# Second mixture of experts: every other batch sparse, its token-expert pairs placed by expert in 31 blocks after the gathers; the other batches dense over two steps

## The chip, the cores and the metric

The kernel runs on one core of a Trainium2 chip. The metric is the device time of one execution in microseconds; less is better. The kernel before took 5938.79 us (median of three executions, 5938.62 to 5942.21). Everything is float32, apart from small bfloat16 tables of inverse counts.

## The reference, cut to what matters

Four layers work on x of 6250 nodes by 256 features: a graph layer, a mixture of experts (one routing decision for all tokens), a relational graph layer with 8 edge types, and a second mixture of experts with routing per token. Each adds its result to x.

```python
# relational graph layer: 200,000 edges, sorted by dst
seg  = dst * 8 + edge_type
mean = (segment_sum(x[src], seg) / max(count, 1)).reshape(n, 8, 256)
x    = x + relu(einsum('nri,rio->no', mean, W) + x @ W_root + bias)

# second mixture of experts: 8 experts, 256 -> 512 -> 256, top 2 per token
q     = layernorm(x)
probs = softmax(q @ gate_w + gate_b)
top2_vals, top2_idx = top_k(probs, 2)
cw    = zeros.at[token, top2_idx].add(top2_vals)       # 6 of 8 gates are zero
for e in range(8):
    acc += cw[:, e] * (gelu(q @ W1[e] + b1[e]) @ W2[e] + b2[e])
x     = x + acc
```

## The kernel before, in words

The nodes are 50 tiles of 128 rows (6400 with padding), in 25 batches of two tiles (256 tokens). The edges are 392 groups of 512, in 49 turns of 8 groups. Since edges are sorted by destination, the turns that a batch needs are known once the input is; a table `turns` in the kernel holds them, and every engine reads it (`turns_of_step`): two turns for most batches, none to three for the others.

**Gathers.** POOL (`pool_gather`, the DMA at line 211) fetches the source rows of a group with four indirect DMAs of 128 rows of 1 KB each into one of 8 ring slots of G. It waits until DVE has added the group that used the slot before (`added`) and until ACT has copied the slot's indices (`idx`, line 228). In the second layer the table is `table1`, made by the middle part of the kernel: the rows times the weights of each edge type.

**A group** in the second graph layer: DVE compares edge types (TT, line 269); PE picks each edge's inverse count by a small product (line 315); DVE builds from it the scaled one-hot matrix S (lines 246 and 256); PE multiplies S by the gathered rows (line 321: four products, 8 records, as a float32 product leaves two); DVE adds the result to `acc` (line 275). S and the banks are double buffered. A group that spans two tiles takes the path once more for the second tile.

**A step** of the last part (`step(b)`, run for b = 0 to 24 and once without sums) takes the turns of batch b and puts between their groups the expert work of batch b-1, in the order written in the dictionaries `early` (first turn) and `late` (second turn). Their keys say before which group's product a unit stands. Units are `hidden(b, e)` (line 776: 8 products, 16 records, gelu on ACT, line 600) and `output(b, e)` (line 787: 16 records; DVE multiplies by the gate and adds, line 1193), `make_gates`, the transposition of the gates (line 795) and the gated biases (line 801). A third turn has no units; where a turn is missing, its units run alone. At the end of a step: `hidden(7)`, `output(6)`; then DVE normalises batch b (`norm`, with the square root on ACT, line 607), PE transposes q (line 664), ACT copies qT, PE forms the logits (line 813), `output(7)` follows and ACT stores batch b-1. SP loads the rows of x (`load_x2`) into the buffer that q uses. All eight experts' weights lie in SBUF (`wx`), loaded once at the start of this part. Every batch goes through all 8 experts, and the gates zero what isn't chosen.

The order is the program's: each engine follows its own stream and waits on semaphores that count up.

Of the kernel before, what the change touches and what calls it, by code (L numbers as in the profile page):

```python
# [5 lines left out]
P = 128  # L6
# [21 lines left out]
PAD_NODE = N  # L28
CAPACITY = float(-(-N * 5 // (4 * NE)))
# [9 lines left out]
def gnn_ffn_two_layers(nc, x, src, dst, typ, wgt, dst_flat, typ_flat, W_gnn0, Wr, br, W1_0, b1_0, W2_0, b2_0,  # L39
# [3 lines left out]
    x2_dram = nc.dram_tensor("x2_dram", (NP, D), F32, kind="Internal").ap()  # L43
    range_dram = nc.dram_tensor("range_dram", (NG, 2), I32, kind="Internal").ap()
# [5 lines left out]
    with ctx:  # L50
# [98 lines left out]
        with ExitStack() as last:  # L149
            G1 = sb("G1", [P, RINGS[1], 4, D], F32, last)  # L150
            S1 = sb("S1", [P, 3, 4, P], F32, last)
            typ_rows = sb("typ_rows", [3 * R, TYPE_RING, GE], I32, last)
            TT = sb("TT", [3 * R, 2, 4, P], BF16, last)
            q = sb("q", [P, 2, D], F32, last)
            x2in = q
            qT = sb("qT", [P, KD, TOK], F32, last)
# [12 lines left out]
            mv3 = sb("mv3", [P, 2, 2], F32, last)  # L169

# [15 lines left out]
            "pool_passed").split()}  # L186
        x_in = [sem(f"x_in{c}") for c in range(CHUNKS)]
        y_out = [sem(f"y_out{r}") for r in range(4)]
        rows_in = [sem(f"rows_in{k}") for k in range(TYPE_RING)]
        gathered = [[sem(f"gathered{layer}_{k}") for k in range(RINGS[layer])] for layer in range(2)]  # L190
        seg = [{n: sem(f"{n}{layer}") for n in "idx scaled S mm added Sx mmx W Wx TT".split()} for layer in range(2)]
# [200 lines left out]
        range_regs_dve = [nc.vector.alloc_register(f"range_dve{n}") for n in range(2 * RINGS[0])]  # L392
        range_regs_pe = [nc.tensor.alloc_register(f"range_pe{n}") for n in range(2 * RINGS[0])]
# [35 lines left out]

        @block.sync  # L430
        def _(sp):
# [80 lines left out]
            def load_x2(b):  # L512

                sp.wait_ge(s["qT_ps"], b + 1)
# [6 lines left out]
            sp.wait_ge(s["o_out"], 16 * NB)  # L521

        @block.scalar
        def _(act):
# [69 lines left out]
            def hidden(b, e):  # L594
                for u in range(2):

                    act.wait_ge(s["u1_ps"], b * (2 * NE) + (2 * e + u + 1))
# [11 lines left out]
            def transposed(b):  # L609

                act.wait_ge(s["qT_ps"], b + 2)
                nc.scalar.copy(qT[:, :, :].rearrange("p k t -> p (k t)"), bank[7][:, :]).then_inc(s["qT_sb"], 1)
# [6 lines left out]
            def store(b):  # L619

                act.wait_ge(s["o_ready"], b + 1)
                act.dma_start(tiles_of(out)[:, bass.ds(b * 2, 2), :], acc[:, bass.ds(b * 2, 2), 0:D]).then_inc(s["o_out"], 16)

            def step(b, sums=True, experts=True):
                def h(e):
                    return lambda: hidden(b - 1, e)

                early = {0: [h(0), h(1)], 2: [h(2)], 5: [h(3)], 7: [h(4)]}
                late = {0: [h(5)], 3: [h(6)]}
                if not experts:  # L630
                    turns_of_step(act, b, lambda i, units: act_turn(act, 1, i))
                elif sums:
                    turns_of_step(act, b, lambda i, units: act_turn(act, 1, i, units), early, late)
                else:
                    alone(early)
                    alone(late)
                if experts:
                    hidden(b - 1, NE - 1)
                if sums:
                    spread(b)  # L640
                    transposed(b)
                    exps(b)
                if experts:
                    store(b - 1)

            steps(act, step)

        @block.tensor
        def _(pe):

            pe.sem_inc(s["qT_ps"], 1)
# [117 lines left out]
            def hidden(b, e):  # L769
                for u in range(2):  # L770

                    pe.wait_ge(s["u1_sb"], b * (2 * NE) + (2 * e + u + 1))
# [7 lines left out]
            def output(b, e):  # L780

                pe.wait_ge(s["u1_sb"], b * (2 * NE) + (2 * e + 4))

                pe.wait_ge(s["u2_sb"], b * NE + (e + 1))
# [6 lines left out]
            def transpose_gates(b):  # L791

                pe.wait_ge(s["cw_ready"], b + 1)
# [4 lines left out]
            def gated_biases(b):  # L798
                pe.wait_ge(s["cwT_sb"], b + 1)
# [9 lines left out]
            def logit_products(b):  # L809
                pe.wait_ge(s["qT_sb"], b + 1)  # L810
                for t in range(2):
                    for k in range(KD):
                        mm = pe.matmul(bank[7][:, t * NE:(t + 1) * NE], qT[:, k, t * P:(t + 1) * P],
# [3 lines left out]
            def step(b, sums=True, experts=True):  # L817
                def h(e):
                    return lambda: hidden(b - 1, e)

                def y(e):
                    return lambda: output(b - 1, e)
# [4 lines left out]
                if not experts:  # L827
                    turns_of_step(pe, b, lambda i, units: pe_turn(pe, 1, i))
                elif sums:
                    turns_of_step(pe, b, lambda i, units: pe_turn(pe, 1, i, units), early, late)  # L830
                else:
                    alone(early)
                    alone(late)
                if experts:
                    hidden(b - 1, NE - 1)
                    output(b - 1, NE - 2)
                if sums:
                    transpose_q(b)
                    logit_products(b)
                if experts:  # L840
                    output(b - 1, NE - 1)

            steps(pe, step, lambda: pe.wait_ge(s["experts_in"], 16 * 2 * NE))

        @block.vector
        def _(dve):
# [262 lines left out]
            def read_logits(b):  # L1109
# [3 lines left out]
                dve.wait_ge(s["lg_ps"], b + 1)  # L1113
# [8 lines left out]
            def make_gates(b):  # L1122
# [9 lines left out]
                for n in range(2):  # L1132
# [4 lines left out]
                    v.tensor_tensor(gs[:, 2, :, :], gs[:, 1, :, :], over_experts(gcol[:, 0, :]), ALU.is_equal)  # L1137
                    dve.drain()
# [7 lines left out]
                    v.scalar_tensor_tensor(out=gs[:, 1, :, :], in0=gs[:, 3 + n, :, :], scalar=-4.0, in1=gs[:, 1, :, :],  # L1146
                                           op0=ALU.mult, op1=ALU.add)
# [4 lines left out]
            def norm(b):  # L1152
# [16 lines left out]
                dve.drain()  # L1169
                for t in range(2):  # L1170
# [4 lines left out]
            def gates_copied(b):  # L1175
                dve.wait_ge(s["cwT_ps"], b + 1)
# [3 lines left out]
            def start_output(b):  # L1180

                dve.wait_ge(s["bias_ps"], b + 1)
                batch = bass.ds(b * 2, 2)
# [3 lines left out]
            def add_expert(b, e):  # L1187
                dve.drain()

                dve.wait_ge(s["u2_ps"], b * NE + (e + 1))  # L1190
                for t in range(2):
                    rows = acc[:, bass.ds(b * 2 + t, 1), 0:D].rearrange("p a d -> p (a d)")
# [4 lines left out]
            def step(b, sums=True, experts=True):  # L1197
                def y(e):
                    return lambda: add_expert(b - 1, e)


                early = {0: [lambda: make_gates(b - 1)], 2: [lambda: gates_copied(b - 1)],
                         3: [lambda: start_output(b - 1), y(0)], 5: [y(1)], 7: [y(2)]}
                late = {0: [y(3)], 3: [y(4)], 6: [y(5)]}
                if not experts:
                    turns_of_step(dve, b, lambda i, units: dve_turn(dve, 1, i))
                elif sums:
                    turns_of_step(dve, b, lambda i, units: dve_turn(dve, 1, i, units), early, late)
                else:
                    alone(early)  # L1210
                    alone(late)
                if sums:
                    norm(b)
                if experts:
                    add_expert(b - 1, NE - 2)
                if sums:
                    read_logits(b)
                if experts:
                    add_expert(b - 1, NE - 1)
                    dve.drain().then_inc(s["o_ready"], 1)  # L1220

            steps(dve, step)

# [58 lines left out]
```

## Time and profile before

| | |
|---|---|
| median of 3 executions | 5938.79 us |
| the profiled execution | 5940.0 us (span of its records: 5940.0 us) |
| PE busy | 4598.7 us, 77% |
| POOL busy | 3086.8 us, 52% |
| DVE busy | 2353.9 us, 40% |
| ACT busy | 1654.3 us, 28% |
| first layer's gathers and products | about 60 to 2150 us |
| middle part (first experts, table1) | about 2150 to 2945 us |
| second layer's gathers | 2947.0 to 5768.7 us |

A PE record is one pass of a product; its length in the profile holds its wait in the pipeline too, so that two neighbours overlap, and the time from one start to the next is what counts. DMA-issuing and branch instructions are not counted as busy; time at a branch appears as idle with the releaser "issue". Gathers are recorded as POOL instructions. [...]

### The profile page before, as it was taken

To read this page: it belongs to the slowest core of one execution; us is meant where nothing else is said; L and a number is where in the kernel's file an instruction comes from. 1 tells how busy PE (TensorE), PEld (TensorE's weight loads), DVE (VectorE), ACT (ScalarE), POOL (GpSimd) and SP (SyncE) were. 2 spreads that over 40 slices of the span, in tenths; PEclk is the share of its full clock that TensorE was granted. 3 is DMA by queue.
4 is the path that set the end of the run, shared out by engine and by line. 5 is a ranking of instruction groups with operands and counts; after the bars stand their busy time and mean duration, and the time that the engine had idled before them with its cause. 6 is when DMAs were issued, how large, how long until landed. Compare 5 with 4: busy or idle time off the path is not lost.

```text
span 5940.0 us, 78093 instructions
## 1 busy us (share of the span) xinstructions
PE 4598.7 (77%) x18810; PEld 3470.3 (58%) x18811; DVE 2353.9 (40%) x7015; ACT 1654.3 (28%) x3984; POOL 3086.8 (52%) x3206
## 2 busy tenths in 40 slices
PE   3565565655556579999878899888988898898888
PEld 2444444444444446666567777676767676776767
DVE  5333333333333332222254444444444444344342
ACT  2444344444444322222211211111111111211212
POOL 5777777777777700000175455546555455356440
PEclk8878888787877889999989999999999999999999
DMA  5333333333333321221343233323323232233230
GB/s 177 102 102 102 102 102 102 102 100 102 101 102 102 102 67 69 76 76 70 126 134 91 76 89 89 87 78 96 88 84 88 73 89 82 64 88 98 72 77 9
DMA packets 241919, 540.12 MB, mean 91 GB/s; under 512 B 62481, under 2 KB 102555, under 8 KB 241380
## 3 DMA queue, kind: packets, MB, share of 16 engines
q0 software_dynamic: 150528, 411.24, 24.4%
q1 hardware_dynamic: 77652, 107.15, 5.4%
q10 hardware_dynamic: 13200, 14.94, 0.8%
q8 instruction: 289, 4.73, 0.3%
q14 instruction: 250, 2.05, 0.1%
HBM read 461.00 MB, written 72.09 MB: 90 GB/s over the span
## 4 chain that ended last, share of the span: by engine, by line
PE 58%; POOL 17%; issue 11%; DVE 6%; DVEq 4%; DMA 2%; ACT 2%; POOLq 0%; ACTq 0%; SPq 0%
POOL G L211 17%; PE bank L321 17%; PE bank L776 13%; PE bank L787 11%; PE bank L745 6%; PE bank L729 3%; PE bank L718 3%; PE bank L315 2%; DVE S L256 2%; DMA G<-table,idx_slot 2%; PE bank L676 1%; PE bank L664 1%; PE bank L751 1%; DVEq L195 1%; DVE acc L275 1%
## 5 line engine op out<-in xcount | busy, mean ns | idle before, releaser
L211 POOL DMA_INDIRECT G<-table,idx_slot x3136 | 3039.0, 969 | 1845.4 <-issue 952.5
L321 PE MATMUL bank<-G,S 128*128 128x264 f32 (+1 forms) x7040 | 2031.0, 441 | 951.4 <-DVE S L250 437.7
L321 PEld LDWEIGHTS bank<-G,S 128*128 128x128 f32 x7040 | 1461.1, 217 | 1406.5 <-issue 970.1
L776 PE MATMUL bank<-qT,wx 128*128 128x256 f32 x3200 | 816.4, 414 | 150.2 <-issue 149.7
L600 ACT ACTIVATE qh<-bank,b1e 128x256 f32<-128x256 f32 x800 | 335.1, 470 | 2020.7 <-PE bank L776 2020.7
L275 DVE TENSOR_TENSOR acc<-acc,bank 128x264 f32 (+1 forms) x880 | 374.2, 425 | 1220.9 <-PE bank L321 1132.7
L776 PEld LDWEIGHTS bank<-qT,wx 128*128 128x128 f32 x3200 | 659.6, 209 | 272.5 <-issue 166.0
L787 PE MATMUL bank<-wx,qh 128*128 128x256 f32 x3200 | 738.2, 384 | 25.8 <-issue 20.8
L256 DVE SCALAR_TENSOR_TENSOR S<-iota,rel_node,bank 128x128 f32<-128x128 f32 x1760 | 496.0, 343 | 479.3 <-PE bank L315 449.4
L787 PEld LDWEIGHTS bank<-wx,qh 128*128 128x128 f32 x3200 | 610.8, 193 | 119.3 <-issue 30.0
L231 ACT ACTIVATE G<-G,w_e 128x256 f32<-128x256 f32 x1568 | 666.6, 496 | 0.0
L424 POOL TENSOR_TENSOR ln_rs<-ln_ve,minus_half 128x2 f32<-128x2 f32 x50 | 34.8, 696 | 805.1 <-DVE ln_ve L1063 805.1
L745 PE MATMUL bank<-Wrel,hnT 128*128 128x512 f32 x800 | 351.6, 593 | 0.7 <-ACT hnT L572 0.7
L250 DVE TENSOR_TENSOR S<-iota,rel_node 128x512 f32<-128x512 f32 x440 | 305.3, 694 | 32.8
L228 ACT COPY idx_slot<-src_i 128x4 int32 x392 | 74.5, 190 | 834.3 <-DMA G<-table,idx_slot 833.7
L269 DVE TENSOR_SCALAR TT<-typ_rows,lane 24x512 bf16<-24x512 int32 x392 | 188.4, 490 | 258.5 <-issue 253.2
L246 DVE TENSOR_SCALAR rel_node<-dst_f,tile_base 128x4 f32 x880 | 212.3, 241 | 186.7 <-issue 186.7
L1193 DVE SCALAR_TENSOR_TENSOR acc<-bank,cwS,acc 128x256 f32 (+1 forms) x400 | 175.2, 480 | 205.0 <-PE bank L787 178.9
L745 PEld LDWEIGHTS bank<-Wrel,hnT 128*128 128x128 f32 x800 | 152.2, 190 | 170.6 <-issue 167.2
L578 ACT COPY Y<-bank 128x512 f32<-128x512 f32 x200 | 117.1, 586 | 425.6 <-PE bank L745 425.6
L315 PE MATMUL bank<-invT,TT 24*128 x1760 | 175.4, 220 | 63.0 <-DVE TT L269 63.0
L315 PEld LDWEIGHTS bank<-invT,TT 24*128 24x128 bf16 x1760 | 101.2, 94 | 208.1 <-issue 204.2
(172 smaller groups left out, 2288.9 us busy)
## 6 DMA issues: line engine op xcount, KB each, us to landing
table<-Y SPq DMA_DIRECT2D x200, 256.0 KB, 2.0
G<-table,idx_slot POOLq DMA_INDIRECT x3136, 2.8
typ_rows<-in_typ_flat SPq DMA_DIRECT2D x392, 48.0 KB
wx<-in_W ACTq DMA_DIRECT2D x16, 512.0 KB, 13.9
wx<-in_x SPq DMA_DIRECT2D x5, 1280.0 KB, 13.4
table<-acc SPq DMA_DIRECT2D x5, 1280.0 KB, 7.0
x_dram<-wx SPq DMA_DIRECT2D x25, 256.0 KB, 2.2
q<-x_dram SPq DMA_DIRECT2D x25, 256.0 KB
```

The lines of the kernel that those rows point to most:

```text
L211: pool.indirect_dma_start(G[:, k, j, 0:D], None, table[:, :], bass.IndirectOffsetOnAxis(ap=idx_slot[:, k, j:j + 1], axis=0),).then_inc(gat ...
L231: last = nc.scalar.activation(G0[:, k, j, 0:D], G0[:, k, j, 0:D], ACT.Copy, scale=w_e[:, bass.ds(g * 4 + j, 1)])
L246: nc.vector.tensor_scalar(rel_node[:, :], dst_f[:, bass.ds(g * 4, 4)], tile_base[:, bass.ds(t, 1)], None, ALU.subtract)
L250: return nc.vector.tensor_tensor(S[:, slot, :, :], iota[:, :].unsqueeze(1).to_broadcast([P, 4, P]), rel_node[:, :].unsqueeze(2).to_broadca ...
L256: last = nc.vector.scalar_tensor_tensor(out=S[:, slot, j, :], in0=iota[:, :], scalar=rel_node[:, j:j + 1], in1=ps[:, j * P:(j + 1) * P], o ...
L275: return nc.vector.tensor_tensor(rows, rows, ps[:, 0:width], ALU.add)
L315: last = pe.matmul(ps[:, j * P:(j + 1) * P], TT[:, slot, j, :], invT[:, bass.ds(t * P, P)], start=True, stop=True)
L321: last = pe.matmul(ps[:, 0:width], S[:, slot, j, :], G[:, k, j, 0:width], start=(j == 0), stop=(j == 3))
L600: gelu = nc.scalar.activation(qh[:, e % 2, f, :], bank[4 + u][:, v * TOK:(v + 1) * TOK], ACT.Gelu, bias=b1e[:, e, f:f + 1])
L745: mm = pe.matmul(bank[4 + r % 2][:, :], hnT[:, k, t * P:(t + 1) * P], Wrel[:, k, r * 2 * D:(r + 1) * 2 * D], start=(k == 0), stop=(k == KD ...
L776: mm = pe.matmul(bank[4 + u][:, v * TOK:(v + 1) * TOK], W1e[:, e, k, f * P:(f + 1) * P], qT[:, k, :], start=(k == 0), stop=(k == KD - 1))
L787: mm = pe.matmul(bank[6][:, t * D:(t + 1) * D], qh[:, e % 2, f, t * P:(t + 1) * P], W2e[:, e, f, :], start=(f == 0), stop=(f == KF - 1))
```

## The change

Of the 25 batches the 12 odd ones (batches 1, 3, ..., 23) become sparse; the 13 even ones stay dense. The loop's body now holds two steps: `step(2j+1, j, half=0)` and `step(2j+2, j, half=1)`. The dense batch 2j is spread over both, experts 0 to 3 in the first half and 4 to 7 in the second. The dense batch 24 runs alone behind the loop.

For a sparse batch the step still makes norm, logits and the two chosen experts; it keeps the two gates (in `var_eps`), the two one-hot rows (in spare columns of `acc`), mean and deviation. q's transposition of a sparse batch is written over q. SP's `load_x2` therefore waits for the logits of the batch before, not for the transposition.

Behind the loop DVE counts the pairs per expert with two small products on PE (`tri`, `ones`), gives each expert whole blocks of 256 rows, 31 blocks in all (24 tiles x 2 pairs x 128 / 256 + 7), and derives each pair's row (`place`) and each block's expert (`blk_e`). POOL scatters the normalised rows to `xbuf` in DRAM (48 indirect DMAs), which SP cleared at the start of the kernel. For each block SP loads the rows, the expert's W1 (512 KB, from DRAM) and b2 (3 buffers each); PE transposes, multiplies by W1 and by W2 (in SBUF, addressed by a register); ACT copies and does gelu; DVE adds b2; POOL stores the block to `ybuf`. When all are stored, POOL gathers the two rows of each token (48 indirect DMAs), DVE multiplies by the gates and adds, and SP stores the batch. These buffers lie in G1, S1 and typ_rows, which are free by then.

```diff
+PAIRS = NB // 2
+ST = 2 * PAIRS
+BLK = 2 * P
+NBLK = ST * 2 * P // BLK + NE - 1
+XR = 3
+YGR = 8
...
-            step(0, experts=False)
+            step(0)
             weights_in()
-            with eng.Fori(1, NB) as b:
-                step(b)
-            step(NB, sums=False)
+            with eng.Fori(0, PAIRS) as j:
+                step(j * 2 + 1, j, half=0)
+                step(j * 2 + 2, j, half=1)
...
# PE, step
-                early = {-1: [h(0)], 0: [h(1)], 1: [y(0)], 2: [lambda: transpose_gates(b - 1), h(2)],
-                         3: [lambda: gated_biases(b - 1)], 4: [y(1)], 5: [h(3)], 6: [y(2)], 7: [h(4)]}
-                late = {-1: [y(3)], 0: [h(5)], 2: [y(4)], 3: [h(6)], 5: [y(5)]}
...
+                elif half == 0:
+                    turns_of_step(pe, b, lambda i, units: pe_turn(pe, 1, i, units),
+                                  {-1: [h(0)], 1: [h(1)], 2: [lambda: transpose_gates(d)], 4: [lambda: gated_biases(d)],
+                                   5: [y(0)], 7: [h(2)]},
+                                  {1: [y(1)], 3: [h(3)]})
+                    output(d, 2)
                 else:
+                    turns_of_step(pe, b, lambda i, units: pe_turn(pe, 1, i, units),
+                                  {-1: [h(4)], 1: [h(5)], 3: [y(4)], 5: [h(6)], 7: [y(5)]}, {1: [h(7)]})
+                    output(d, 6)
+                transpose_q(b)
+                logit_products(b, sparse_qT if half == 0 else qT)
+                if half is not None:
+                    output(d, 3 if half == 0 else 7)
...
# PE, behind the loop
+            pe.wait_ge(s["pairs_ready"], 1)
+            pe.matmul(bank[2][:, 0:ST * NE], tri, oh12.rearrange("p s e -> p (s e)"), start=True, stop=True)
+            pe.matmul(bank[2][:, ST * NE:2 * ST * NE], ones[:, :], oh12.rearrange("p s e -> p (s e)"),
+                      start=True, stop=True).then_inc(s["rank_ps"], 1)
+            hidden(PAIRS, 0)
+            hidden(PAIRS, 1)
+            transpose_gates(PAIRS)
+            gated_biases(PAIRS)
+            for e in range(NE):
+                output(PAIRS, e)
+                if e + 2 < NE:
+                    hidden(PAIRS, e + 2)
...
+            block_rows(0)
+            for j in range(NBLK):
+                if j + 1 < NBLK:
+                    block_rows(j + 1)
+                block_hidden(j)
+                if j >= 1:
+                    block_output(j - 1)
+            block_output(NBLK - 1)
...
# POOL, behind the gathers
+            pool.wait_ge(s["xbuf_clear"], 16)
+            pool.wait_ge(s["place_ready"], 1)
+            for t in range(ST):
+                pool.wait_ge(s["rows_ready"], t + 1)
+                for n in range(2):
+                    pool.indirect_dma_start(
+                        xbuf[:, :], bass.IndirectOffsetOnAxis(ap=place[:, n, t:t + 1], axis=0), qst[:, t % 4, :], None,
+                    ).then_inc(sent[t % 4], 16)
+            for j in range(NBLK):
+                pool.wait_ge(s["v2_sb"], j + 1)
+                pool.dma_start(tiles_of(ybuf)[:, 2 * j:2 * j + 2, :],
+                               ys[:, j % XR, :].rearrange("p (t d) -> p t d", t=2)).then_inc(y_blk_out[j % XR], 16)
+            for k in range(XR):
+                pool.wait_ge(y_blk_out[k], 16 * len(range(k, NBLK, XR)))
+            for t in range(ST):
+                if t >= YGR:
+                    pool.wait_ge(s["s_ready"], (t - YGR) // 2 + 1)
+                for n in range(2):
+                    pool.indirect_dma_start(
+                        yg[:, t % YGR, n, :], None, ybuf[:, :],
+                        bass.IndirectOffsetOnAxis(ap=place[:, n, t:t + 1], axis=0),
+                    ).then_inc(y_back[t % YGR], 16)
...
# SP
+            sp.dma_start(xbuf.rearrange("(a p) d -> a p d", p=P),
+                         x[NP - P:NP, :].unsqueeze(0).to_broadcast([2 * NBLK, P, D])).then_inc(s["xbuf_clear"], 16)
...
+            for j in range(XR):
+                load_weights(j)
+            for k in range(4):
+                sp.wait_ge(sent[k], 32 * (ST // 4))
+            for j in range(XR):
+                load_rows(j)
+            for j in range(XR, NBLK):
+                load_rows(j)
+                load_weights(j)
...
# DVE, the rows for the scatters
+            for t in range(4):
+                rows_to_send(t)
+            make_gates(2 * PAIRS, PAIRS)
+            gates_copied(PAIRS)
+            start_output(PAIRS)
+            for e in range(NE):
+                add_expert(PAIRS, e)
+                for t in range(4 + e * (ST - 4) // NE, 4 + (e + 1) * (ST - 4) // NE):
+                    rows_to_send(t)
+            dve.drain().then_inc(s["o_ready"], 1)
```

## Rows read from the trace of the kernel before

**Rows 1.** The page's chain (shares of the span) and its costliest groups

```profile
PE 58%; POOL 17%; issue 11%; DVE 6%; DVEq 4%; DMA 2%; ACT 2%; POOLq 0%; ACTq 0%; SPq 0%
...
L211 POOL DMA_INDIRECT G<-table,idx_slot x3136 | 3039.0, 969 | 1845.4 <-issue 952.5
...
L776 PE MATMUL bank<-qT,wx 128*128 128x256 f32 x3200 | 816.4, 414 | 150.2 <-issue 149.7
L787 PE MATMUL bank<-wx,qh 128*128 128x256 f32 x3200 | 738.2, 384 | 25.8 <-issue 20.8
```

**Rows 2.** Busy time by stretch; columns as in the header line; last clock, DMA share, GB/s

```profile
core 0: us, PE busy (x) PEld busy (x) DVE busy (x) ACT busy (x) POOL busy (x), PEclk, DMA share, GB/s
150.00:2150.00 2000.00, 1175.87 (x3770) 839.32 (x3770) 732.78 (x1968) 832.36 (x2045) 1474.07 (x1499) 0.80 0.35 101
...
3046.00:5800.00 2754.00, 2435.78 (x11347) 1942.74 (x11347) 1242.11 (x4007) 517.74 (x1298) 1421.08 (x1490) 0.94 0.30 84
...
4077.00:4112.00 35.00, 24.98 (x110) 17.84 (x111) 19.38 (x63) 2.06 (x5) 25.08 (x26) 0.85 0.41 117
```

**Rows 3.** PE in order of time: start, duration, line; transpositions of q, two pairs

```profile
4836.02 0.66 PE L664 MATMUL bank<-ident,q 128*128 128x128 f32 x4
4955.82 0.66 PE L664 MATMUL bank<-ident,q 128*128 128x128 f32 x4 [0.21 <-DVEq L1173]
...
5798.13 0.66 PE L664 MATMUL bank<-ident,q 128*128 128x128 f32 x4
5868.12 0.66 PE L664 MATMUL bank<-ident,q 128*128 128x128 f32 x4
```

**Rows 4.** PE in order of time, the step from 4836 to 4956

```profile
4846.22 6.14 PE L776 MATMUL bank<-qT,wx 128*128 128x256 f32 x16 [4.25 <-issue]
...
4899.15 3.62 PE L787 MATMUL bank<-wx,qh 128*128 128x256 f32 x16
...
4946.81 5.35 PE L776 MATMUL bank<-qT,wx 128*128 128x256 f32 x16 [2.77 <-issue]
```

**Rows 5.** PE in order of time, a turn without units (4077 to 4112)

```profile
4079.94 1.03 PE L315 MATMUL bank<-invT,TT 24*128 x8 [3.00 <-DVE TT L269]
4082.06 3.78 PE L321 MATMUL bank<-G,S 128*128 128x256 f32 x8 [1.10 <-DVE S L256]
...
4098.99 1.99 PE L321 MATMUL bank<-G,S 128*128 128x256 f32 x8
...
4101.71 1.99 PE L321 MATMUL bank<-G,S 128*128 128x256 f32 x8 [0.41 <-DVE S L256]
```

**Rows 6.** Second layer's gathers: durations ns min/median/max; one in order of time

```profile
L211 POOL DMA_INDIRECT G<-table,idx_slot x1568: 940/946/1454, 2947.0 to 5768.7; - x196
...
2949.58 0.95 POOL L211 DMA_INDIRECT G<-table,idx_slot  x1 [0.30 <-issue]
```

**Rows 7.** DVE and ACT in order of time at a step's end

```profile
4947.87 0.69 DVE L1157 SCALAR_TENSOR_TENSOR acc<-acc,q 128x512 f32 x1 [3.25 <-issue]
...
4949.79 0.17 DVE L1166 TENSOR_SCALAR sd<-mv 128x2 f32<-128x2 f32 x1
...
4953.05 1.28 ACT L607 ACT_TABLE_LOAD   x1
```

**Rows 8.** DMA: a stretch (columns as rows 2); issues, KB, us to landing

```profile
2960.00:2970.00 10.00, 3.35 (x14) 2.58 (x15) 2.23 (x7) 0.00 (x0) 7.56 (x9) 0.50 1.06 354
...
wx<-in_W ACTq DMA_DIRECT2D x16, 512.0 KB, 13.9
...
G<-table,idx_slot POOLq DMA_INDIRECT x43, 5.9
...
out_dram<-acc ACTq DMA_DIRECT2D x25, 256.0 KB, 3.0
```

**Rows 9.** PE in order of time, the last dense expert units

```profile
5924.57 3.62 PE L776 MATMUL bank<-qT,wx 128*128 128x256 f32 x16
...
5928.02 3.62 PE L787 MATMUL bank<-wx,qh 128*128 128x256 f32 x16
```

More of the change, by code:

```diff
@@ L617, in exps, with store @@
                 nc.scalar.activation(gs[:, 1, :, :], gs[:, 0, :, :], ACT.Exp).then_inc(s["exp_out"], 1)
[L619 to L624, printed above, removed]
+            def store(d):
+                act.wait_ge(s["o_ready"], d + 1)
+                act.dma_start(tiles_of(out)[:, bass.ds(d * 4, 2), :], acc[:, bass.ds(d * 4, 2), 0:D]).then_inc(s["o_out"], 16)
@@ L625, in h, with step @@
+            def step(b, d=None, half=None):
                 def h(e):
[L626 to L630, printed above, removed]
+                    return lambda: hidden(d, e)
+                if half is None:
                     turns_of_step(act, b, lambda i, units: act_turn(act, 1, i))
-                elif sums:
-                    turns_of_step(act, b, lambda i, units: act_turn(act, 1, i, units), early, late)
-                else:
-                    alone(early)
-                    alone(late)
@@ L637, in step @@
[L637 to L644, printed above, removed]
-            steps(act, step)
+                elif half == 0:
+                    turns_of_step(act, b, lambda i, units: act_turn(act, 1, i, units),
+                                  {0: [h(0)], 2: [h(1)]}, {0: [h(2)], 4: [h(3)]})
+                else:
+                    turns_of_step(act, b, lambda i, units: act_turn(act, 1, i, units),
+                                  {0: [h(4)], 2: [h(5)], 6: [h(6)]}, {2: [h(7)]})
@@ new lines, in step, with block_rows @@
+                spread(b)
+                transposed(b, sparse_qT if half == 0 else qT)
+                exps(b)
+                if half == 1:
+                    store(d)
+            steps(act, step)
+            for e in range(NE):
+                hidden(PAIRS, e)
+            store(PAIRS)
+            def block_rows(j):
+                act.wait_ge(s["blk_x_ps"], j + 1)
+                nc.scalar.copy(xT[:, j % 2, :, :].rearrange("p k c -> p (k c)"), bank[j % 2][:, :]
+                               ).then_inc(s["blk_x_sb"], 1)
@@ L807, in transpose_q, with logit_products @@
                 transposes(bank[7], q, s["qT_ps"])
[L809 removed]
+            def logit_products(b, rows):
                 pe.wait_ge(s["qT_sb"], b + 1)
@@ L1195, in add_expert, with step @@
                 fma.then_inc(s["u2_sb"], 1)
-            def step(b, sums=True, experts=True):
+            def step(b, d=None, half=None):
                 def y(e):
[L1199 to L1205, printed above, removed]
+                    return lambda: add_expert(d, e)
+                if half is None:
@@ L1220, in step @@
+                norm(b, keep=half == 0)
+                if half is not None:
+                    add_expert(d, 2 if half == 0 else 6)
+                read_logits(b)
+                if half is not None:
+                    add_expert(d, 3 if half == 0 else 7)
+                if half == 1:
                     dve.drain().then_inc(s["o_ready"], 1)
             steps(dve, step)
+            pairs = acc[:, 0:4 * PAIRS, D:GW].rearrange("p (j a) e -> p j a e", a=4)
+            first, second = pairs[:, :, 2:4, :], pairs[:, :, 0:2, :]
@@ new lines, in _ @@
+            dve.drain()
+            v.scalar_tensor_tensor(out=cum[:, a, :, :], in0=over_tiles(cumblk[:, 2, :]), scalar=float(BLK),
+                                   in1=cum[:, a, :, :], op0=ALU.mult, op1=ALU.add)
+            v.tensor_reduce(ends_f, ends, AX.X, ALU.add)
+            dve.drain()
+            v.memset(blk_e[:, NBLK:], 0)
+            v.tensor_scalar(blk_e[:, 0:NBLK], ends_f, float(NE - 1), None, ALU.min)
+            for n, chosen_pair in enumerate((first, second)):
+                dve.drain()
+                v.tensor_tensor(by_pair(cum[:, 1 - a, :, :]), by_pair(cum[:, a, :, :]), chosen_pair, ALU.mult)
+                dve.drain()
+                v.tensor_reduce(place_f[:, n, :], cum[:, 1 - a, :, :], AX.X, ALU.add)
```

293 lines of the change are left out of this document (231 added, 62 removed).

## The prediction

> **What bounds the kernel now.** I read the page's chain and groups first, then busy time by stretch, then the single steps. PE holds 58% of the chain, and its two expert lines hold the largest share of its work: 3,200 records each for L776 and L787 [rows 1]; a float32 product leaves two records, so one expert's hidden half or output half is 16 records. In the second layer (3046 to 5800 us) PE is busy 2,436 of 2,754 us at a granted clock of 0.94, while POOL issues gathers for 1,421 us only; in the first layer, which has no experts between its groups, PE is busy 59% and POOL 74% [rows 2]. One gather occupies POOL for 0.95 us and the next starts 1.25 us after it [rows 6]: 32 gathers, one turn, take 40 us.
>
> A step is read from one transposition of q to the next: 4836.02 to 4955.82, 119.8 us [rows 3]. I counted all of them that way: 18 steps of 115.6 to 124.9 us with two turns, three of 146 to 150 with three, two of 94 and 95 with one, and the last one of 70.0 with none [rows 3]. POOL needs 80 us for two turns, so PE sets the step, and POOL waits for freed ring slots.
>
> [...]
>
> **What the change removes.** Twelve of 25 batches leave the dense loop; a dense batch spreads its 16 units over two steps, so every step issues 8 instead of 16. A unit at full clock takes 3.45 us from its start to the next (5924.57 to 5928.02) [rows 9]. PE alone would give 8 x 3.45 = 27.6 us per step. It will not give all of it, because these units now cover DVE's part of each group (one-hot matrix, add, types), and fewer of them stand between groups. What a turn costs with none is shown at 4077 to 4112: 35 us; groups follow each other at about 2.7 us (4098.99 to 4101.71) instead of the 2.25 us that PE needs, after 3.0 us of idling at the start of the turn and products of 3.78 us at a fallen clock (0.85 over the turn) [rows 2, 5].
>
> By parts, for a two-turn step of the first half:
> - start: 16.3 us, unchanged.
> - turn one: four units less, -13.8; h(1) moves behind the first group, so that group waits for its one-hot matrix, and groups 3, 5 and 7 run at DVE's pace: +3.3. 36.4 us.
> - turn two: two units (one before the second group, one before the fourth) instead of five. The bare turn's 34.7 us, plus 6.9, minus some 4.5 us of its waits that they cover: 37.
> - end: the last gelu of h(7) no longer stands before the square root. sd is ready at 4949.79, and the root's table load started only at 4953.05, behind two gelu pairs [rows 7]; then table, root, reciprocal, q: 9.0 us instead of 11.8, although a unit is gone.
> Sum 98.7; the second half likewise 98. I take 21 us saved per two-turn step of the possible 27.6 (bounds: 17, where every removed unit exposes 1.3 us, and 27.6). Three-turn steps save 19, since their last unit ran without a pause before it; the one-turn steps and the last step save 26 each, as their late units stand alone.
> 18 x 21 + 3 x 19 + 3 x 26 = 513 us. The last transposition, now at 5868.12 [rows 3], comes at 5355. A step of 98 us is above POOL's 80, so gathers stay hidden.
>
> The two copies added to each sparse make_gates, the two in norm, and SP's later x2 load (after the logits, not after the transposition) lie beside PE work and have a whole step: nothing.
>
> The clearing of xbuf (8.1 MB, on SP, at the first layer's start) runs beside gathers. The like is the 8.4 MB of expert weights from 2944 on: 354 GB/s in all, gathers landing 5.9 us after issue beside it, POOL still issuing at its rate [rows 8]. I take 3 us (0 to 20). [...] Nobody waits for it until 5350, so the sum would be the same within those 20 us.
>
> **What the change adds behind the last step** (us from the last transposition, T):
> - T+7 the last add; about 36 small DVE operations order the pairs, at 0.17 (128x2) to 0.69 us (128x512) [rows 7] and 0.08 between them, with the two rank products between: place_ready at T+20.
> - The last dense batch waits for its gates, which come after the ordering and four rows: T+29. Then 14 units of 3.45: T+78. Before it ended at about T+63.
> - POOL's 48 scatters start at T+20. No row shows a scatter; the nearest is the gather, 1.25 us [rows 6], as the same 128 rows of 1 KB go the other way: 60 us, and the last rows come from DVE only with the last expert. Issued T+82, landed T+86 (bounds: 0.95 and 2.5 us each, the latter +60).
> - First block in: load 3 us, transposition, copy: T+90.
> - 31 blocks. PE: transpositions 0.55, hidden 3.45, output 3.45 = 7.45 us; the three loads with the store are 1,152 KB, 3.3 us at the 354 GB/s of [rows 8]; ACT 5 operations, about 2.8 us; DVE one. So PE bounds: 231 us, plus 4 for the first and last handover: T+325. Bounds of a block: 7.2 and 9 us (-8, +48).
> - The last y stored by POOL, 3 us as the output store lands in 3.0 [rows 8]: T+328. 48 gathers at 1.25 = 60, the last landing 2.8, two multiply-adds, the store 3.4: T+396.
> The new waits stand at the ends of their queues: behind SP's wait for the scatters are all row loads of the blocks, for which PE waits (the T+86 term); behind POOL's wait for all y stores are the last gathers (T+328); the waits for place_ready on PE and ACT pass at T+20, long before their blocks.
>
> The profiled execution lasted 5940.0 us, 1 us over the median of 5938.8. 5355 + 3 + 396 = 5754, minus 1, rounded: **5750 us**, 3.2% faster. 71.9 us after T became 396, so 324 of the 513 are given back.
>
> [...] The gathers of the second layer, beside DVE's TENSOR_SCALARs of every group, took 940/946/1454 ns [rows 6], so the worst meeting cost 0.5 us. [...]
>
> **Rivals.**
> 1. *The removed units come out at full price.* DVE's lead is enough to hide the one-hot work behind the eight units left. For it: most bare groups in the dense turns show no wait, and the ring is full at each turn. Against it: the bare turn [rows 5]. 27.6 for 26 us or so per step: 24 x 27 = 650 saved, last transposition at 5218, total **5615**. If POOL's 80 us bound the steps it would be lower still, but PE work alone is 92.
> 2. *The clock falls over the thinner steps* (the slower side). The first layer, whose PE waits for gathers, was granted 0.80, the dense steps 0.94 [rows 2]. A step then has 71 us of full-clock work (18 group products at 2.25, 8 units at 3.45, 3 for the rest); at 0.80 instead of 0.94 spread over it, that is 13 us more per step, 24 x 13 = 312: **6060**, slower than before. It decides from 8 us per step. Against it: the bare turn, thinner than any new one, still had 0.85, and its later products ran at full clock. [...]
> 3. *Blocks run at a dearer pace*: expert index in a register for every output product, loads late by a block, DVE's add or POOL's store. For it: nothing like this loop is in the trace, and POOL's plain store is unseen. At 9.5 us a block, and scatters and last gathers at 1.8 us: +64 + 50 = **5865**.
>
> **How the numbers follow.** Forecast as worked (within 60 us) 0.50; rival 1 0.22; rival 3 0.21; rival 2 or anything else that is slower 0.06; 0.01 for no change. Range 5590 to 5870: it holds the forecast, rival 1 and most of rival 3. One measurement tells 0.2% (12 us) from nothing. Faster 0.93, same 0.01, slower 0.06.
>
> **What would show it.** Two-turn steps 97 to 100 us between transpositions (rival 1: 92; rival 2: above 107 with a clock near 0.8); POOL's gaps before gathers still ended by DVE's add; last transposition near 5355; scatters at 1.25 us each; L-lines of the blocks with 7.5 us from block to block and no PE wait for a DMA; some 400 us behind the last transposition. The prediction is wrong if steps fall under 93 or rise over 104, if a block takes over 9 us, or if the layer becomes bound by its gathers.

## The result, and the profile after

The changed kernel took 5861.99 us (median of 4 executions, 5851.69 to 5875.57) beside 5940.5 us for the kernel before (median of 4): ratio 0.9869, 95% interval 0.9853 to 0.9886, 1.3% faster. Forecast were 3.2% (5750 us). The time lies inside the range of 5590 to 5870 us, but the gain is 78 us where some 190 were forecast.

The walk from transposition to transposition says at once where to look. The two rows below from PE's timeline of the changed kernel are the first and the last transposition of q (start, duration, line), as in [rows 3].

```profile
3139.56 1.12 PE L798 MATMUL bank<-ident,q 128*128 128x128 f32 x4 [4.94 <-DVEq L1376]
...
5456.80 0.66 PE L798 MATMUL bank<-ident,q 128*128 128x128 f32 x4 [1.74 <-DVEq L1376]
```

The kernel before has the same first row here:

```profile
3040.03 1.11 PE L664 MATMUL bank<-ident,q 128*128 128x128 f32 x4 [4.98 <-DVEq L1173]
```

That cuts the execution into three, which add up to the difference of the two profiled spans (5859.3 - 5940.0 = -80.7 us):

| part | before | after | difference | forecast |
|---|---|---|---|---|
| start to the first transposition of q | 3040.0 | 3139.6 | +99.5 | +3 |
| 24 steps | 2828.1 | 2317.2 | -510.9 | -513 |
| behind the last transposition | 71.9 | 402.5 | +330.6 | +324 |

The steps and the tail came near the forecast. The missing 100 us were lost ahead of the second layer's steps. There the change adds the clearing of xbuf; experiment 1 tests whether it alone is the cause (theory A) or some other edit is. Busy time of 60 to 260 us, before and after (columns as in [rows 2]):

```profile
60.00:260.00 200.00, 112.10 (x344) 80.53 (x344) 78.75 (x182) 81.41 (x203) 152.62 (x155) 0.80 0.35 101
```

```profile
60.00:260.00 200.00, 49.90 (x156) 35.42 (x156) 38.20 (x73) 33.97 (x85) 76.72 (x78) 0.79 0.26 90
```

POOL issued 78 gathers instead of 155. It was not slower at issuing; it waited. PE's timeline of the changed kernel, beginning with PE's first product, has one group every 30 us, where POOL's rate (a gather every 1.25 us, four in a group) would give one every 5:

```profile
97.95 3.88 PE L363 MATMUL bank<-G,S 128*128 128x264 f32 x8 [97.95 <-ACT G L273]
126.95 3.74 PE L363 MATMUL bank<-G,S 128*128 128x264 f32 x8 [25.12 <-ACT G L273]
157.20 3.88 PE L363 MATMUL bank<-G,S 128*128 128x264 f32 x8 [26.50 <-ACT G L273]
187.46 3.88 PE L363 MATMUL bank<-G,S 128*128 128x264 f32 x8 [26.38 <-ACT G L273]
```

Each group is released by ACT's scaling, ACT waits for the gather (27 to 28 us each time), and POOL waits for slots: its waits in that stretch (who waited for whom, us in total, times, longest):

```profile
POOL G L253 <- DVE acc L317: 99.9, 5, 25.6
```

The DMA view of the stretch names what was in the way. The clearing is the whole of q1 (packets, MB, share of 16 engines), and where it runs and hardly any gathered row gets through, the second row shows 54 GB/s:

```profile
GB/s 98 148 148 134 146 145 147 148 112 146 56 54 54 56 77 123 56 54 54 56 79 123 56 54 54 30 66 135 54 54 49 49 79 93 107 89 105 105 105 105
...
q1 hardware_dynamic: 122, 7.86, 9.1%
...
G<-table,idx_slot POOLq DMA_INDIRECT x78, 3.7
```

122 packets of 7.86 MB: 64 KB each. The clearing is issued at 51.1 us and its last packets fall between 210 and 215 us, so it takes some 160 us. In the stretch 100 to 140 us, its own line reads:

```profile
q1 hardware_dynamic: 32, 2.10, 12.1%
```

12.1% of 16 engines is the whole time of 1.9 engines, hence "two engines" in what follows. The 3.7 us above are a median of landings that were seen; the longest landing of a gather in the whole run was 124.7 us, and 7.2 us in the kernel before (changed kernel first, then before):

```profile
DMA to landing us min/median/max: 2.6/2.8/124.7
```

```profile
DMA to landing us min/median/max: 2.6/2.8/7.2
```

### The profile page after: what moved, and what is told of

Same layout as the page of the kernel before. It is cut to its first block, busy times and chain, and to the rows that moved or that the text cites. A ratio compares the mean times of both kernels' runs of the same rounds, so it can differ in the third digit from the quotient of the medians.

```text
span 5859.3 us, 73822 instructions
## 1 busy us (share of the span) xinstructions
PE 4204.4 (72%) x16786; PEld 3118.6 (53%) x16787; DVE 2326.9 (40%) x6962; ACT 1548.8 (26%) x3741; POOL 3202.1 (55%) x3333
## 4 chain that ended last, share of the span: by engine, by line
PE 45%; POOL 18%; issue 13%; DVE 10%; DVEq 7%; DMA 3%; ACT 2%; another core or an unknown queue 2%; ACTq 1%; POOLq 0%; SPq 0%
POOL G L253 17%; PE bank L363 15%; PE bank L879 6%; PE bank L921 5%; PE bank L910 5%; DVE S L298 4%; PE bank L852 3%; PE bank L863 3%; DMA G<-table,idx_slot 2%; PE bank L1009 2%; PE bank L1024 2%; DVEq L237 1%; PE bank L357 1%; DVE TT L311 1%
## 5 line engine op out<-in xcount | busy, mean ns | idle before, releaser
L363 PE MATMUL bank<-G,S 128*128 128x264 f32 (+1 forms) x7040 | 2099.3, 453 | 1136.5 <-ACT G L273 552.6
L363 PEld LDWEIGHTS bank<-G,S 128*128 128x128 f32 x7040 | 1500.0, 223 | 1623.3 <-issue 1182.7
L714 ACT ACTIVATE qh<-bank,b1e 128x256 f32<-128x256 f32 x416 | 174.5, 471 | 1263.4 <-PE bank L910 1263.4
L921 PE MATMUL bank<-wx,qh 128*128 128x256 f32 x1664 | 424.2, 413 | 66.8 <-issue 64.6
L910 PE MATMUL bank<-qT,wx 128*128 128x256 f32 x1664 | 411.0, 404 | 56.4 <-issue 55.4
L921 PEld LDWEIGHTS bank<-wx,qh 128*128 128x128 f32 x1664 | 344.1, 209 | 129.9 <-issue 76.0
L910 PEld LDWEIGHTS bank<-qT,wx 128*128 128x128 f32 x1664 | 340.2, 206 | 119.1 <-issue 65.9
L311 DVE TENSOR_SCALAR TT<-shared,lane 24x512 bf16<-24x512 int32 x392 | 192.0, 499 | 220.9 <-issue 211.6
L852 PE MATMUL bank<-h0T,wx 128*128 128x256 f32 x800 | 182.7, 387 | 16.9 <-ACT h0T L673 16.9
```

The costliest lines, as they stand in the source:

```text
L311: return nc.vector.tensor_scalar(TT[:, k % 2, :, :].rearrange("p j e -> p (j e)"), typ_rows[:, k % TYPE_RING, :], lane8[0:3 * R, :], None, ...
L363: last = pe.matmul(ps[:, 0:width], S[:, slot, j, :], G[:, k, j, 0:width], start=(j == 0), stop=(j == 3))
L852: mm = pe.matmul(bank[1 + u % 2][:, v * TOK:(v + 1) * TOK], Wsel1[:, n, k, f * P:(f + 1) * P], h0T[:, k, :], start=(k == 0), stop=(k == KD ...
L910: mm = pe.matmul(bank[4 + u][:, v * TOK:(v + 1) * TOK], W1e[:, e, k, f * P:(f + 1) * P], qT[:, k, :], start=(k == 0), stop=(k == KD - 1))
L921: mm = pe.matmul(bank[6][:, t * D:(t + 1) * D], qh[:, e % 2, f, t * P:(t + 1) * P], W2e[:, e, f, :], start=(f == 0), stop=(f == KF - 1))
```

## The experiments

**1. The clearing alone, in the kernel before.**

```diff
...
+            sp.dma_start(xbuf.rearrange("(a p) d -> a p d", p=P),
+                         x[NP - P:NP, :].unsqueeze(0).to_broadcast([62, P, D])).then_inc(s["xbuf_clear"], 16)
...
+            sp.wait_ge(s["xbuf_clear"], 16)      # at the very end
             sp.wait_ge(s["o_out"], 16 * NB)
```

> The kernel before, with nothing but the clearing of xbuf added (8.1 MB from DRAM to DRAM, same place on SP, same access pattern, waited for only at the end). [...] Rival B, that the delay comes from other edits (buffers shared, semaphores, longer program): under 5945 us.

6044.39 us against 5941.09 of the kernel before: ratio 1.0173 (1.0156 to 1.019), +103 us. The first transposition of q comes at 3136.2 us instead of 3040.0, so 96 us of it are lost ahead of the second layer's steps. POOL's waits in 60 to 260 us are those of the changed kernel (99.9 us there):

```profile
POOL G L212 <- DVE acc L276: 101.0, 5, 25.6
```

The rival, some other edit of the change, is out: one DMA brings the whole loss.

**2. The same bytes over 16 engines in 1 KB pieces** (in the changed kernel, as all that follow; experiments 5 to 9 also have this edit, and it is not shown again).

```diff
-            sp.dma_start(xbuf.rearrange("(a p) d -> a p d", p=P),
-                         x[NP - P:NP, :].unsqueeze(0).to_broadcast([2 * NBLK, P, D])).then_inc(s["xbuf_clear"], 16)
+            sp.dma_start(xbuf.rearrange("(a p) d -> p a d", p=P),
+                         x[NP - P:NP, :].unsqueeze(1).to_broadcast([P, 2 * NBLK, D])).then_inc(s["xbuf_clear"], 16)
```

> The changed kernel with the clearing written with the partition outermost: 128 rows x 62 blocks of 1 KB, so that the slowest dimension is 128 and 16 engines share it in 1 KB pieces. Theory A (few engines, large packets): the gathers interleave with it, at most 15 us are lost, total 5760 to 5780 us, 1.4 to 1.7% under the changed kernel. Rival C (it is the 16 MB read and written beside the gathers that cost, whatever their form): the first layer stays 60 us or more behind, total over 5820 us.

5770.37 us, ratio 0.9708 (0.969 to 0.9727). The clearing lands 36.7 us after its issue (between 60 and 84 us its queue takes 80.8% of 16 engines, the time of 12.9, in packets of 1 KB, 6244 for 6.39 MB, and with the 25.5% of the gathers' queue all 16 are busy), and POOL's gathers in the stretch are back to 155. The first transposition of q comes at 3035.6 us:

```profile
60.00:260.00 200.00, 116.19 (x352) 82.13 (x352) 79.75 (x186) 81.54 (x203) 152.60 (x155) 0.78 0.45 135
...
xbuf<-in_x SPq DMA_DIRECT2D x1, 7936.0 KB, 36.7
```

The rival that the bytes themselves cost is out.

**3. Two engines, but 512-byte pieces** (as two transfers of half rows; POOL waits for both).

```diff
...
-            sp.dma_start(xbuf.rearrange("(a p) d -> a p d", p=P),
-                         x[NP - P:NP, :].unsqueeze(0).to_broadcast([2 * NBLK, P, D])).then_inc(s["xbuf_clear"], 16)
+            for c in range(2):
+                sp.dma_start(xbuf.rearrange("(a p) d -> a p d", p=P)[:, :, c * P:(c + 1) * P],
+                             x[NP - P:NP, c * P:(c + 1) * P].unsqueeze(0).to_broadcast([2 * NBLK, P, P])
+                             ).then_inc(s["xbuf_clear"], 16)
```

> The changed kernel with the clearing as two transfers of half rows (512 B pieces), slowest dimension still 62, so still two engines. If the size of the packets is what holds the gathers up, the loss goes nearly away (5760 to 5800 us) although the clearing takes longer; if it is that two engines carry it, the gathers have to share those two with twice the number of pieces and the loss stays or grows (5850 us or more). I expect something between, nearer the first: 5800.

5763.2 us, ratio 0.9702 (0.9682 to 0.9721): no loss. My guess of something between was wrong; with small pieces the loss is gone. The clearing was still running at 260 us and ended between 300 and 305, and POOL did not notice (152.19 us busy, 155 gathers). The longest landing of a gather was 7.0 us. The second line is the clearing's own from 100 to 200 us, 1.7 engines' worth of time:

```profile
60.00:260.00 200.00, 112.73 (x336) 80.42 (x336) 77.31 (x178) 79.72 (x198) 152.19 (x155) 0.77 0.45 134
...
q1 hardware_dynamic: 6403, 3.28, 10.8%
```

**4. 64 tiles instead of 62, large pieces.**

```diff
-    xbuf = nc.dram_tensor("xbuf", (NBLK * BLK, D), F32, kind="Internal").ap()
+    xbuf = nc.dram_tensor("xbuf", (64 * P, D), F32, kind="Internal").ap()
...
-                         x[NP - P:NP, :].unsqueeze(0).to_broadcast([2 * NBLK, P, D])).then_inc(s["xbuf_clear"], 16)
+                         x[NP - P:NP, :].unsqueeze(0).to_broadcast([64, P, D])).then_inc(s["xbuf_clear"], 16)
```

> The changed kernel with xbuf 64 instead of 62 tiles long, nothing else: 3% more bytes, still 64 KB packets, but 64 divides by 16. If the number of engines decides, the clearing is over in some 25 to 40 us and the loss is that long at most: 5780 to 5800 us. If packet size alone decides, the loss stays at 100 us (5860).

5769.77 us, ratio 0.9713 (0.9693 to 0.9732): 3% more bytes, 92 us less. The clearing lands in 33.6 us, and the longest landing of a gather was 18.3 us, which the ring of 8 slots (40 us at POOL's rate) covers. So large pieces do no harm when they are over quickly, and two engines do none when their pieces are small. The loss takes both: 64 KB packets, and on so few engines that they last 160 us. How many engines carry the clearing is measured by the share of its queue: with 62 tiles the time of 1.9 of 16 for some 160 us, with 64 the time of 12.5 between 60 and 84 us (78.1%) and of 15.0 from 62 to 75 us (93.9%), where 62 packets carry 4.06 MB, 65.5 KB each. In what way the packets hold a gather up no run shows; the engines are not told apart in these profiles.

**5. Two more units in each step's second turn**, to price a unit at a place where groups stand bare. `again` is the eight float32 products of a hidden unit once more, with their result dropped.

```diff
-                                  {1: [y(1)], 3: [h(3)]})
+                                  {1: [y(1)], 3: [h(3)], 5: [again], 7: [again]})
...
-                                  ..., 7: [y(5)]}, {1: [h(7)]})
+                                  ..., 7: [y(5)]}, {1: [h(7)], 5: [again], 7: [again]})
```

> The kernel with the clearing spread over 16 engines (5770 us), plus two further hidden units (8 float32 products each, result dropped) before the sixth and the eighth group of every step's second turn, 21 to 22 of 24 steps with such a turn and the rest in a row. Theory (the sparse steps expose DVE's part of the groups that no unit precedes): a unit there costs 3.45 us of PE less the waits of the groups behind it, 0.4 to 0.9 each, so about 2.4 us: 48 x 2.4 = 115 us, total 5885. Rival (units come and go at full price, 3.45 us): 48 x 3.45 = 166 us, total 5936.

5883.95 us, ratio 0.9898 (0.9883 to 0.9913). Against experiment 2 that is 0.0190 of 5941 us = 113 us, 2.35 us for each of 48 units (the two intervals leave about 0.3 us). Full price (3.45) is out. In the two profiled executions the 24 steps differ by 121 us, 2.5 us for each unit. The added unit is L960; the group behind it finds its one-hot matrix ready:

```profile
3319.41 1.99 PE L363 MATMUL bank<-G,S 128*128 128x256 f32 x8
3321.24 3.62 PE L960 MATMUL bank<-qT,wx 128*128 128x256 f32 x16
3324.79 0.39 PE L357 MATMUL bank<-invT,TT 24*128 x4
3325.12 1.99 PE L363 MATMUL bank<-G,S 128*128 128x256 f32 x8
```

**6. A unit ahead of the second turn's first group.**

```diff
# PE, half 0 and half 1 (DVE's and ACT's dictionaries follow)
-                                  {1: [y(1)], 3: [h(3)]})
+                                  {-1: [y(1)], 1: [h(3)]})
...
-                                  {-1: [h(4)], 1: [h(5)], 3: [y(4)], 5: [h(6)], 7: [y(5)]}, {1: [h(7)]})
+                                  {-1: [h(4)], 1: [h(5)], 3: [y(4)], 5: [h(6)]}, {-1: [y(5)], 1: [h(7)]})
```

> The kernel with the clearing spread over 16 engines (5770 us), with output(1) and output(5) put ahead of the second turn's first group, where PE now idles 4.5 to 5.5 us, and hidden(3) and hidden(7) before its second group; the same units. Theory (part of the 21 instead of 27.6 us per step is this uncovered turn start with the fallen clock behind it): 2 to 3.5 us less per step, total 5690 to 5720. Rival (the units only change places, and their old place covered as much): 5760 to 5775.

5678.84 us, ratio 0.9551 (0.9537 to 0.9566): 93 us under experiment 2, 3.9 us per step, a little more than expected. The 24 steps of the two profiled executions (2326.5 and 2247.0 us) give 3.3 us per step. Experiment 2's turn start, then this one's. In the first PE idles 4.45 us and its next group product takes 3.78 us, at a granted clock of 0.50 (1.00 being full speed); in the second a unit of 3.72 us stands there after 1.38 us, and the next group product takes 1.99 us, at 1.00:

```profile
3283.08 1.03 PE L357 MATMUL bank<-invT,TT 24*128 x8 [4.45 <-DVE TT L311]
3285.25 3.78 PE L363 MATMUL bank<-G,S 128*128 128x256 f32 x8 [1.13 <-DVE S L298]
3288.82 3.90 PE L921 MATMUL bank<-wx,qh 128*128 128x256 f32 x16
```

```profile
3278.87 3.72 PE L921 MATMUL bank<-wx,qh 128*128 128x256 f32 x16 [1.38 <-issue]
3282.52 0.61 PE L357 MATMUL bank<-invT,TT 24*128 x8
3284.20 1.99 PE L363 MATMUL bank<-G,S 128*128 128x256 f32 x8 [1.07 <-DVE S L298]
```

**7. No units in the steps** (one execution only; the expert sums of batches 0, 2, ..., 22 are left out).

```diff
-                                  {-1: [h(0)], 1: [h(1)], 2: [lambda: transpose_gates(d)], 4: [lambda: gated_biases(d)],
-                                   5: [y(0)], 7: [h(2)]},
-                                  {1: [y(1)], 3: [h(3)]})
-                    output(d, 2)
+                                  {2: [lambda: transpose_gates(d)], 4: [lambda: gated_biases(d)]}, {})
```

> The kernel with the clearing spread over 16 engines, without any hidden and output unit in the steps (the dense batches' expert sums of the first twelve are left out); gates, norm and logits stay. If units are worth their full 3.45 us, a two-turn step falls from 97.5 to 70 and POOL's 80 us become the bound; if DVE's part shows, as I predicted from the one turn without units in the trace before, it falls to 83 to 88 us and the gathers still don't bind it. Total 5770 - 24 x 12 = 5480 against 5770 - 24 x 17.5 = 5350 us.

5496.35 us, near the 5480 of the theory and far from the rival's 5350. Two-turn steps last 82 to 96 us (first ones 84.8, 82.1 and 86.2), 87 on average, against 70 by the rival. POOL's 80 us are near, so the length of the steps alone doesn't tell what paces them. PE's waits do: in this stretch nearly all are for DVE, a few for ACT, and none is for a gather. The stretch of its steps, and PE's two longest waits in it:

```profile
3121.00:5098.00 1977.00, 1209.89 (x5191) 858.50 (x5192) 1032.37 (x3519) 145.39 (x475) 1372.85 (x1425) 0.78 0.39 110
...
PE bank L357 <- DVE TT L311: 299.6, 84, 9.6
PE bank L363 <- DVE S L298: 252.9, 320, 2.8
```

The granted clock is 0.78, as low as in the first layer (0.80), and yet the step is near the 83 to 88 us that the bare turn of [rows 5] promised, for that turn had a slow product too (3.78 us, at a granted clock of 0.50).

**8. W1 loaded for three blocks only** (28 loads of 512 KB left out, so later blocks use another expert's W1).

```diff
-                if j >= XR:
-                    sp.wait_ge(s["v1_ps"], 2 * (j - XR) + 2)
-                sp.dma_start(W1s[:, j % XR, :, :], W1_1[bass.ds(e, 1), :, :].rearrange("a (k p) f -> p (a k) f", p=P)
-                             ).then_inc(w1_blk_in[j % XR], 16)
+                if j < XR:
+                    sp.dma_start(W1s[:, j % XR, :, :], W1_1[bass.ds(e, 1), :, :].rearrange("a (k p) f -> p (a k) f", p=P)
+                                 ).then_inc(w1_blk_in[j % XR], 16)
...
-                pe.wait_ge(w1_blk_in[j % XR], 16 * (j // XR + 1))
+                pe.wait_ge(w1_blk_in[j % XR], 16)
```

> The kernel with the clearing spread over 16 engines, with only the first three blocks' W1 loaded (28 loads of 512 KB left out; the later blocks multiply by the wrong expert's W1). Theory (the block loop is bound by PE, 7.35 us a block, and three buffers hide the loads): 5765 to 5775 us, block pace the same. Rival (the blocks of 8 us and more are late loads): 5755 us or less, no block above 7.4.

5768.63 us, ratio 0.9709 (0.9691 to 0.9727), the same as with all loads. PE bounds the block loop. Four of its blocks still last 7.6 to 8.2 us, so the rare long blocks are no late W1 loads. The trace names another load: in three of the four PE waits 0.3 to 0.65 us for the block's rows from xbuf, as here. Why these rows come late no run shows.

```profile
5482.89 0.60 PE L797 MATMUL bank<-ident,G 128*128 128x128 f32 x4
5491.04 0.66 PE L797 MATMUL bank<-ident,G 128*128 128x128 f32 x4 [0.65 <-DMA G<-xbuf]
```

**9. All together**, with DVE sending three more rows before the last dense batch's first expert.

```diff
             make_gates(2 * PAIRS, PAIRS)
+            rows_to_send(4)
             gates_copied(PAIRS)
+            rows_to_send(5)
             start_output(PAIRS)
+            rows_to_send(6)
...
```

> All together: clearing over 16 engines, the units ahead of the second turn's first group, and DVE sending three more rows to POOL before the last dense batch's first expert, so that the scatters' pauses (some 10 us in sum) close. Expected: 45 to 80 us from the order, 6 to 9 us from the rows: 5685 to 5715 us, 4.0 to 4.3% under the kernel before. If the scatters are late for another reason, the row part shows nothing.

5671.01 us (5 executions), ratio 0.9542 (0.9529 to 0.9555): 4.6% under the kernel before, the best here, and below the 5685 to 5715 expected, as experiment 6 had gained more than expected. The scatters, first to last start, took 62.3 us instead of 69.2 in the changed kernel. POOL's waits for rows behind the first scatter fell from 10.0 to 2.9 us in all (89.3 and 74.0 with the wait for the ordering, 79.3 and 71.1). The whole is 8 us under experiment 6, which the intervals don't tell apart; in the traces the scatters are 6 us shorter than experiment 6's too (62.3 against 68.6). Scatters of the changed kernel, then of this one (durations ns min/median/max, first and last start):

```profile
L489 POOL DMA_INDIRECT xbuf<-G,shared x48: 965/971/1104, 5479.8 to 5549.0; - x48
```

```profile
L489 POOL DMA_INDIRECT xbuf<-G,shared x48: 967/971/1109, 5289.1 to 5351.4; - x48
```

## Why the prediction was wrong, point by point

**The step that failed: the clearing of xbuf.** The prediction took "3 us (0 to 20)" and it was 99.5. Two things went wrong there. The likeness was false: the 8.4 MB of weights in [rows 8] go to 128 partitions, with all 16 engines busy (share 1.06), in small pieces (4969 packets for 6.63 MB of them, 1.3 KB on average), and the gathers still land after 5.9 us; I compared bytes where the form decided. And of a clearing that takes long I asked only who waits for it. Nobody does before the scatters. What the runs showed in its place is a term of 100 us: the gathers beside the clearing land so late that the 8 ring slots run out and POOL waits 99.9 us for a free slot; over many engines (5769.77 us) or with small packets (5763.2 us) the term is gone. Why they land late beside those packets no run shows: no view here tells the engines apart. With 99.5 in place of 3, the sum is 5850, 0.2% from the measured median.

**The steps: right in sum, partly by luck.** -510.9 us against -513. That the removed units had covered DVE's part is borne out: a unit at a bare place costs 2.35 us by experiment 5, and rival 1 (full price) is out by experiments 5 and 7. PE's waits for DVE over the 24 steps rose from 139.3 to 311.6 us (before, then changed):

```profile
PE bank L321 <- DVE S L256: 103.7, 99, 1.7
PE bank L315 <- DVE TT L269: 35.6, 32, 3.0
```

```profile
PE bank L363 <- DVE S L298: 198.5, 229, 3.5
PE bank L357 <- DVE TT L311: 113.1, 40, 5.7
```

The closeness of the sum is luck in part. The 18 two-turn steps gave 359 us where 378 were forecast, the six others 152 where 135 were, and in four other traces with the same steps the 24 took 2316.8 to 2330.0 us. Within a pair the steps differ more than I had them. In the pair shown here, the first half (second to third row) takes 104.4 us and the second half (first to second row) 93.7, where 98.7 and 98 stood; in most other pairs it is 100.6 and 94. Three two-turn steps lasted over 104 us (104.3, 104.4 and 107.7), which the prediction itself had called a sign of being wrong. Three rows of the changed kernel:

```profile
4240.87 0.60 PE L798 MATMUL bank<-ident,q 128*128 128x128 f32 x4
...
4334.60 0.66 PE L798 MATMUL bank<-ident,q 128*128 128x128 f32 x4 [0.88 <-DVEq L1376]
...
4438.97 0.60 PE L798 MATMUL bank<-ident,q 128*128 128x128 f32 x4
```

I kept the 16.3 us start for both; in the trace of before it runs from 4836.02 [rows 3] to the end of the first hidden unit, 6.14 us from 4846.22 [rows 4], and the turn behind it took 46.9 us, the step's end 11.8. But the second half is reached without the loop's jump. In experiment 2's trace its first hidden unit begins 3.8 us after the output unit before it, with no pause, and takes 3.72 us; at the loop's jump it begins 8.1 us after it, behind 4.37 us of idling, and takes 5.40, at a granted clock of 0.68 (the jump first):

```profile
3229.22 3.70 PE L921 MATMUL bank<-wx,qh 128*128 128x256 f32 x16
3237.29 5.40 PE L910 MATMUL bank<-qT,wx 128*128 128x256 f32 x16 [4.37 <-issue]
```

```profile
3329.85 3.70 PE L921 MATMUL bank<-wx,qh 128*128 128x256 f32 x16
3333.61 3.72 PE L910 MATMUL bank<-qT,wx 128*128 128x256 f32 x16
```

The first half pays part of it back (4.4 us of idling ahead of its output unit at the end, against 2.5 to 2.7 in the second). By halves, the two-turn steps became 16.3 us shorter in the first and 23.6 in the second, on average, where 21 stood for both. My reading is that leaving the units out gave less than forecast, and that the missing jump, which the prediction did not see, made up for most of it: two errors nearly cancelled.

**The clock, rival 2: did not decide.** Granted 0.91 over the steps, between the 0.94 of before and the 0.80 of the first layer; experiment 7 shows 0.78 in bare steps. By the prediction's own sum, 0.91 instead of 0.94 would be 2 us a step, an estimate that no run tests. In experiment 6, where a unit fills the pause, the next group product takes 1.99 us at a granted clock of 1.00, where experiment 2 has 3.78 us at 0.50. The forecast already held that price, in [rows 5].

**The tail: right within 7 us.** T is the last transposition.

| | forecast | measured |
|---|---|---|
| places known, first scatter | T+20 | T+23 |
| last scatter issued | T+82 | T+93 |
| first block's transposition | T+90 | T+97.6 |
| a block | 7.45 | 7.35, four of 7.9 to 8.5 |
| last block's DVE add done | T+325 | T+331 |
| end | T+396 | T+402.5 |

The scatter had no row before; it takes 971 ns and starts every 1.28 us, like a gather. The scatters ended 11 us late: they began 3 us late, and POOL waited 10 us among them for rows that DVE had put behind the dense batch's experts, most of which experiment 9 mends. Rival 3, dearer blocks, is out; but the forecast's "no PE wait for a DMA" did not hold, for in each of the four long blocks PE waited 0.4 to 1.0 us for rows from xbuf. Beside DVE's row normalisations the scatters took 965/971/1104 ns, so none took over 0.14 us more than the shortest; the gathers' row had allowed 0.5.

## What to carry to other kernels

Price a large background transfer by its form first, its bytes second: how many engines it uses, and how large its packets are. Here the same 8.1 MB cost 100 us in one form (64 KB packets, the time of 1.9 engines) and nothing that the time shows in two others (1 KB over the time of 12.9, 512 bytes over 1.7). "Nobody waits for it" is only half the question; the other half is what else moves while it runs, and how late that may land before someone waits. Units that filled the PE stream were worth less here than they cost to run (2.35 us at a bare place, of 3.45): find a stretch of the same trace without them and read what it takes.

## What the runs showed of the hardware that I had not expected

- A DRAM-to-DRAM transfer of 62 x 128 KB went in 64 KB packets, on the time of 1.9 engines, at about 54 GB/s for some 160 us and slowed gathers of 1 KB rows from a group per 5 us to one per 30; with 64 x 128 KB it took the time of 12.5 engines, was over in 33.6 us and cost nothing that the time shows (5769.77 against 5770.37 us in 1 KB pieces).
- Two transfers of 512-byte pieces with the same slowest dimension of 62 ran beside the gathers for some 250 us at no cost that the time shows (5763.2 us), though the clearing itself took longer in this form than the 160 us of the 64 KB packets.
- PE's granted clock over the steps goes 0.94, 0.91, 0.78 with 16, 8 and no units per step, while the time of the 24 steps goes on falling: 2828.1, 2317.2 and 2061.7 us.
